# Gate logits of a mixture-of-experts layer with the gate's weight as the stationary side, in four strips of a bank

**Trace summary.** How to read it: one execution, slowest core, us unless ns; L and a number is a source line. 1 busy time by engine, 2 the same in 40 slices (tenths; PEclk the granted TensorE clock), 3 DMA queues, 4 the chain that set the end, 5 groups by cost and what they waited for, 6 DMA issues and landing times. The chain is left out here.

```text
span 1042.2 us, 23426 instructions
## 1 busy us (share of the span) xinstructions
PE 977.3 (94%) x9050; PEld 812.1 (78%) x9050; DVE 770.7 (74%) x1945; ACT 567.1 (54%) x1454; POOL 242.4 (23%) x214
## 2 busy tenths in 40 slices
PE   2987999999999999999999877898999999999995
PEld 2986878878888888788788546887878888888873
DVE  4799999999999999999999973886512222222498
ACT  0398797899779888788987941111002232222000
POOL 3022113122312221231223211376711111111000
PEclk9999999999999999999999988998999999999998
DMA  7825535645563466456354726834358999965596
GB/s 271 314 80 192 213 135 185 244 158 192 184 245 116 168 236 210 154 185 244 148 189 181 211 87 247 327 146 146 125 210 299 363 351 353 360 218 201 222 373 225
DMA packets 89593, 226.86 MB, mean 218 GB/s; under 512 B 12162, under 2 KB 27086, under 8 KB 78986
## 3 DMA queue, kind: packets, MB, share of 16 engines
q1 hardware_dynamic: 80944, 211.66, 56.7%
q0 software_dynamic: 7680, 13.31, 3.4%
q10 hardware_dynamic: 858, 0.40, 0.1%
HBM read 174.81 MB, written 62.65 MB: 228 GB/s over the span
## 5 line engine op out<-in xcount | busy, mean ns | idle before, releaser
L581 ACT ACTIVATE L<-L,cum_s 128x128 f32<-128x128 f32 x1024 | 310.8, 394 | 13.2 <-DMA L<-cum_rows 13.2
L1085 PE MATMUL bank<-xnT,win 128*128 128x131 f32 (+1 forms) x2304 | 275.0, 278 | 8.5 <-DMA win<-in_L_attn_W_in 7.5
L1085 PEld LDWEIGHTS bank<-xnT,win 128*128 128x128 f32 x2304 | 267.5, 193 | 14.0 <-DMA win<-in_L_attn_W_in 7.7
L591 ACT ACTIVATE L<-L 128x2048 f32<-128x2048 f32 x64 | 121.9, 1905 | 0.1
L1225 PE MATMUL bank<-wout,y 128*128 128x512 f32 x256 | 117.2, 601 | 1.9 <-DVE y L893 1.9
L741 DVE SCALAR_TENSOR_TENSOR cvx<-bank,hw,cvx 128x128 f32<-128x128 f32 x384 | 112.6, 345 | 5.1
L1898 DVE SCALAR_TENSOR_TENSOR tg<-tg,bank 128x256 f32<-128x256 f32 x32 | 13.5, 421 | 136.5 <-ACT tg L1673 136.5
L775 DVE TENSOR_TENSOR L<-L,cbm 128x2048 f32<-128x2048 f32 x48 | 110.2, 2297 | 2.8 <-ACT L L591 2.8
L497 POOL TENSOR_TENSOR L<-L,cbm 128x2048 f32<-128x2048 f32 x16 | 74.2, 4635 | 99.2 <-ACT L L591 99.2
L1225 PEld LDWEIGHTS bank<-wout,y 128*128 128x128 f32 x256 | 47.7, 192 | 54.8 <-issue 52.5
L1181 PE MATMUL bank<-L,xd 128*32 128x128 f32 x2048 | 81.2, 277 | 0.0
(11 more groups left out here) (250 smaller groups left out, 1573.6 us busy)
## 6 DMA issues: line engine op xcount, KB each, us to landing
L<-cum_rows SPq DMA_DIRECT2D x64, 1024.0 KB, 6.8
made_rows<-zeros SPq DMA_DIRECT2D x16, 1024.0 KB, 6.6
w1s<-in_L_ffn_w SPq DMA_DIRECT2D x32, 512.0 KB, 4.8
w3s<-in_L_ffn_w SPq DMA_DIRECT2D x32, 512.0 KB, 6.4
w2s<-in_L_ffn_w SPq DMA_DIRECT2D x32, 512.0 KB, 7.2
w1s<-made_rows SPq DMA_DIRECT2D x16, 1024.0 KB, 7.8
slot_rows<-zeros SPq DMA_DIRECT2D x16, 520.0 KB, 3.8
win<-slot_rows SPq DMA_DIRECT2D x32, 260.0 KB, 5.3
```

Of the source, the lines that this page charges most:

```text
L581: ins = nc.scalar.activation(row, row, ACT.Relu, scale=-1.0, bias=cum_s[:, n % 2, q * PH + h:q * PH + h + 1])
L591: nc.scalar.activation(L[:, q, :, :], L[:, q, :, :], ACT.Exp, scale=-1.0).then_inc(l_rd[q], 1)
L1085: ins = nc.tensor.matmul(into[:, t * wide:(t + 1) * wide], win[:, k, c0 + t * P:c0 + (t + 1) * P], xnT[:, n % 2, k, HALO - halo:HALO + P], ...
```

**Starting point.**

| | before |
|---|---|
| median of 3 runs | 1046.2 us (1044.15 to 1050.19) |
| the profiled execution | 1043.96 us, span 1042.2 us |
| PE busy / PEld busy | 977.3 us (94%) / 812.1 us (78%) |
| DVE, ACT, POOL busy | 770.7, 567.1, 242.4 us |
| L1963, the logits in the second half | 112 passes |
| L1629, an eviction of 128x512 by ScalarE | 597 ns |

**Task.**

```python
logits = x @ gate_w.T                      # (2048, 512) @ (512, 32)
scores = sigmoid(logits); sc = scores + gate_bias
# of 4 groups of 8 experts the two with the largest sum of their best two scores,
# and in those the 4 best experts of every token; weights scores / sum * 2
topk_idx, topk_w = ...
out = moe(x, topk_idx, topk_w, w1, w2, w3)           # 32 experts, at most 128 rows each
shared = silu(x @ shared_gate) * (x @ shared_up) @ shared_down
return x + out + shared
```

**Modification.** The gate's weight becomes the stationary side, and the turned tokens move. Each of the four products over 128 inputs writes its own 32 partitions of bank 6, without summing. ScalarE copies a batch's bank to `parts`, and four products with `parts` as weights and `stack` (four 32x32 unit matrices above one another) as the moving side add the four strips and turn them back into tokens by experts. The tanh then reads them as before. One operation of VectorE makes `stack`, and v_set's counts go up by one. In TensorE's order the sums of batches 0, 1 and 2 stand behind a turn or a down projection; in batch 3 down(4) moves ahead of up(5), and the sums stand between them.

```diff
--- before.py
+++ after.py
@@ -1289,8 +1289,8 @@
                 for c in range(TURNED):
                     wait(e_xnT, c + 1)
                     for k in range(KH):
-                        nc.tensor.matmul(bank[6][:, c * EXPERTS:(c + 1) * EXPERTS], early.xnT[:, c, k, :],
-                                         early.gwT()[:, k, :], start=(k == 0), stop=(k == KH - 1))
+                        nc.tensor.matmul(bank[6][k * EXPERTS:(k + 1) * EXPERTS, c * P:(c + 1) * P],
+                                         early.gwT()[:, k, :], early.xnT[:, c, k, :], start=True, stop=True)
 
             def early_gate():
 
@@ -1328,6 +1328,7 @@
         tri = sb("m_tri", [P, P], BF16)
         ones = sb("m_ones", [P, P], BF16)
         low = sb("low", [P, GROUPS, GROUPS])
+        stack = sb("stack", [P, EXPERTS])
         spare_i = sb("spare_i", [P, 1], I32)
         spare_f = sb("spare_f", [P, 1])
         first_i = sb("first_i", [P, BATCH, EXPERTS], I32)
@@ -1381,6 +1382,8 @@
         te = tg[:, 1, 0:F]
         ae = tg[:, 1, F:2 * F]
 
+        parts = w2s[:, NBUF // 2].rearrange("p a f -> p (a f)")[:, 0:BATCH * P]
+
         def hTe(e):
             return hT[:, 1, KF * (e % 2):KF * (e % 2) + KF, :]
 
@@ -1427,7 +1430,7 @@
         g_set = sem("g_set"); consts = sem("mconsts")
         v_set = sem("v_set"); v_own = sem("mv_own"); g_own = sem("mg_own")
 
-        xnT_ps = sem("m_xnT_ps"); lg_ps = sem("lg_ps"); cnt_ps = sem("cnt_ps"); g_ps = sem("g_ps"); gu_ps = sem("gu_ps")
+        xnT_ps = sem("m_xnT_ps"); part_ps = sem("part_ps"); part_rd = sem("part_rd"); lg_ps = sem("lg_ps"); cnt_ps = sem("cnt_ps"); g_ps = sem("g_ps"); gu_ps = sem("gu_ps")
         dn_ps = sem("dn_ps"); xeT_ps = sem("xeT_ps"); gue_ps = sem("gue_ps"); dne_ps = sem("dne_ps")
 
         var_rd = sem("m_var_rd"); sel_rd = sem("sel_rd"); base_rd = sem("base_rd"); place_rd = sem("place_rd")
@@ -1617,6 +1620,11 @@
                 nc.scalar.activation(xnT(c), bank[0][:, :].rearrange("p (k t) -> p k t", t=P),
                                      ACT.Copy).then_inc(xnT_rd, 1)
 
+            def take_parts(b):
+                on.wait_ge(part_ps, b + 1)
+                on.wait_ge(lg_ps, b)
+                nc.scalar.activation(parts[:, :], bank[6][:, :], ACT.Copy).then_inc(part_rd, 1)
+
             def tanh_logits(b):
                 on.wait_ge(lg_ps, b + 1)
                 on.wait_ge(sel_rd, b)
@@ -1631,25 +1639,29 @@
             take_xnT(2)
             tanh_gate(0)
             take_xnT(3)
+            take_parts(0)
+            take_xnT(4)
             tanh_logits(0)
-            take_xnT(4)
             tanh_gate(1)
             take_xnT(5)
             take_xnT(6)
             take_xnT(7)
             tanh_gate(2)
+            take_parts(1)
+            take_xnT(8)
             tanh_logits(1)
-            take_xnT(8)
             take_xnT(9)
             take_xnT(10)
             tanh_gate(3)
             take_xnT(11)
+            take_parts(2)
             tanh_logits(2)
             take_xnT(12)
             tanh_gate(4)
             take_xnT(13)
             take_xnT(14)
             take_xnT(15)
+            take_parts(3)
             tanh_logits(3)
             for c in range(5, EARLY):
                 tanh_gate(c)
@@ -1705,7 +1717,7 @@
             def normed(b):
 
                 on.wait_ge(rstd_rd, b)
-                on.wait_ge(v_set, 12)
+                on.wait_ge(v_set, 13)
                 for c in range(BATCH * b, BATCH * b + BATCH):
                     nc.vector.tensor_scalar(rows_of(c, 1)[:, 0, 0:HID], x2c(c), mv[:, c, 0:1], rstd[:, c:c + 1],
                                             ALU.subtract, ALU.mult).then_inc(xn_rd, 1)
@@ -1823,6 +1835,8 @@
                 nc.vector.tensor_tensor(bx[:, c % 4, :], bank[down_bank(c)][:, :], bx[:, c % 4, :], ALU.add)\
                     .then_inc(pre_rd, 1)
 
+            nc.vector.tensor_reduce(stack[:, :], ident[:, :].rearrange("p (k e) -> p e k", e=EXPERTS), AX.X, ALU.add)\
+                .then_inc(v_set, 1)
             nc.vector.tensor_copy(tri[:, :], tri_f[:, :]).then_inc(v_set, 1)
             nc.vector.memset(ones[:, :], 1.0).then_inc(v_set, 1)
             nc.vector.memset(base[:, :], 0.0).then_inc(v_set, 1)
@@ -1836,9 +1850,9 @@
             nc.vector.tensor_copy(spare_f[:, :], spare_i[:, :]).then_inc(v_set, 1)
             nc.vector.tensor_copy(first_f[:, :, :], first_i[:, :, :]).then_inc(v_set, 1)
             nc.vector.tensor_copy(rowno[:, :], rowno_i[:, :]).then_inc(v_set, 1)
-            dve.wait_ge(v_set, 17)
+            dve.wait_ge(v_set, 18)
             nc.vector.memset(goes_on[:, :, 0:1], 0.0).then_inc(v_set, 1)
-            dve.wait_ge(v_set, 18)
+            dve.wait_ge(v_set, 19)
             spread_of(1)
             normed(1)
             choose_groups(0)
@@ -1960,10 +1974,19 @@
                 on.wait_ge(xnT_rd, c + 1 - TURNED)
                 on.wait_ge(tl_rd, c // BATCH)
                 for k in range(KH):
-                    ins = nc.tensor.matmul(bank[6][:, j * EXPERTS:(j + 1) * EXPERTS], xnT(c)[:, k, :], gwT[:, k, :],
-                                           start=(k == 0), stop=(k == KH - 1))
+                    ins = nc.tensor.matmul(bank[6][k * EXPERTS:(k + 1) * EXPERTS, j * P:(j + 1) * P], gwT[:, k, :],
+                                           xnT(c)[:, k, :], start=True, stop=True)
                 if j == BATCH - 1:
-                    ins.then_inc(lg_ps, 1)
+                    ins.then_inc(part_ps, 1)
+
+            def add_parts(b):
+
+                on.wait_ge(part_rd, b + 1)
+                wait_set()
+                for j in range(BATCH):
+                    ins = nc.tensor.matmul(bank[6][:, j * EXPERTS:(j + 1) * EXPERTS], parts[:, j * P:(j + 1) * P],
+                                           stack[:, :], start=True, stop=True)
+                ins.then_inc(lg_ps, 1)
 
             def count(b):
 
@@ -1983,7 +2006,7 @@
                                  start=False, stop=True, skip_group_check=True).then_inc(cnt_ps, 1)
 
             def wait_set():
-                on.wait_ge(v_set, 18)
+                on.wait_ge(v_set, 19)
 
             def half(bank_no, w, c):
                 for f in range(KS):
@@ -2027,6 +2050,7 @@
             up(0)
             logits(3)
             turn_xn(4)
+            add_parts(0)
             gate(1)
             logits(4)
             turn_xn(5)
@@ -2040,6 +2064,7 @@
             gate(2)
             logits(7)
             turn_xn(8)
+            add_parts(1)
             up(2)
             logits(8)
             turn_xn(9)
@@ -2053,6 +2078,7 @@
             up(3)
             logits(11)
             down(2)
+            add_parts(2)
             turn_xn(12)
             gate(4)
             logits(12)
@@ -2066,8 +2092,9 @@
             turn_xn(15)
             gate(5)
             logits(15)
+            down(4)
+            add_parts(3)
             up(5)
-            down(4)
             gate(6)
             count(3)
             up(6)
```

**Estimate beforehand.** Bound: from 645 us, a chain of TensorE alternating with routing on VectorE and GpSimd. Terms +0.95, +0.8, -0.9, about +1.4 and about -0.5 were given as +1.8 us; slow clock added +0.8; forecast 1048.8 us, range 1044.5 to 1053.0.

**Outcome.** New time over old: 1.0042, so close to no change.

The changed kernel took 1050.37 us, median of 20 runs (1045.29 to 1059.2), against 1045.94 us, median of 20 (1042.74 to 1050.19), of the kernel before: ratio 1.0042, 95% interval 1.0027 to 1.0057, so 2.8 to 6.0 us slower. The profiled execution took 1045.29 us (span 1043.5 us) and has the lowest time of its 20; it shows the schedule, not the median.

What follows compares the result with a forecast made beforehand.

Steps and rivals of the forecast that it cites:

- what moves this point moves the end: Behind the last count: TensorE is busy almost without a break, so a shift of that count shifts the kernel's end.
- some 9 us less for TensorE, most of it not on the path: Logits of sixteen chunks: eight passes take 0.24 us instead of 0.83, saving some 9 us of TensorE, mostly off the path.
- batch 0 pays 0.95 us: Batch 0, logits to tanh: strips 0.25, eviction 0.60, sums 0.81 and hand-overs now stand in the chain, +0.95 us.
- batch 1 pays 0.8 us: Batch 1: the sums stand ahead of up(2), which the chain passes, +0.8 us.
- batch 2 is absorbed by the wait at its count: Up to the count of batch 2: everything besides the costs of batches 0 and 1 disappears in TensorE's wait there.
- behind it 1.7 us saved, 0.8 paid, and 1.4 of waiting at the count of batch 3: After batch 2's count: three chunks save 1.7 us, sums cost 0.8, and batch 3's count waits about 1.4.
- the early chunks give back 0.5 us at the barrier: Before the stage barrier: the two early chunks give back about 0.5 us, where a store lands at the same time.
- a wait at the count of batch 3 brings the slow clock once more: Projection behind batch 3's count: a wait may bring part of the slow clock (6.24 us against 3.74) again, +0.8 on average.

**Why the prediction held, and where its terms were off.**

The kernel became slower by 0.42% (2.8 to 6.0 us). The main cause is the hand-over from TensorE to VectorE: in two of the four batches the chain that sets the end goes straight through the logits, and the change put an eviction and a group of summing products there, while most of what it saved on TensorE lay in front of waits. The lesser part lies behind the count of batch 2: what three chunks save there, 0.9 us, the sums of batch 3 take back, TensorE waits besides, and the down projection moved ahead of those sums costs half a microsecond. With TensorE's waits filled with products of no use, so that both kernels ran this stage at the full clock, the time from the first up projection to the count of batch 2 rose from 60.91 to 62.53 us and from there to the count of batch 3 from 25.06 to 26.21 us: 2.8 us, and the medians, 1042.11 and 1045.34 us, differ by 3.2 us. Behind the last count hardly anything changed: from there to the end of the span it took 307.1 us in the filled kernel before and 307.2 us in the filled changed one, as the prediction had it when it said that what moves this point moves the end. Doubling the sums in the filled changed kernel made the two stretches 1.8 and 1.2 us longer again, so that work in that place is paid.

Point by point:

- Forecast, some 9 us less for TensorE, most of it not on the path: right in kind. In strips the logits of a chunk take 0.36 us, and 0.81 before; 0.24 had been forecast from rows of the Mamba half in which the next group had strips of the same form. The sums take 3.4 us. And where strips followed a projection, this took 0.1 us longer to their start, and a turn behind them 0.04 us more, as the filled traces show; by these an estimate of what a chunk saves is 0.3 us and not 0.45, some 5 us for sixteen, and about 1.6 us remain behind the sums. The weight loads fell by 8.0 us and the kernel got slower. The Trainium skill, on the page "TensorEngine Tiling (Array Packing)", section "When to Use Tiling", proposes this swap with four column tiles for a free dimension of 32. The trace agrees on the speed of the products. Its section "PSUM Bottleneck" says that tiling speeds TensorE and not the evacuation; here the evacuation of batch 0, 0.60 us, with the sums behind it, was more than the 0.45 us that its last chunk's logits saved ahead of it.
- Forecast, batch 0 pays 0.95 us: the tanh came 1.01 us after the start of its last logits in the filled kernel before and 2.26 us after it in the filled changed kernel, so 1.25 us. The eviction began 0.50 us after the strips' start, for which 0.25 had been put; the sums' passes cost 0.92 us when they follow the eviction, for which 0.81 had been put.
- Forecast, batch 1 pays 0.8 us, since the sums stand ahead of an up projection that the chain passes: about 0.7 us, by the time from the turn of chunk 8 to the choice of experts of batch 1, 9.37 us before and 10.09 after. With the waits filled and that projection at the full clock it is only 0.4 (9.34 and 9.75), and the path is another: VectorE no longer waits for the projection but 0.59 us for the tanh, for which it did not wait in the filled kernel before. These lines show it, the kernel before first:

```profile
674.35 0.22 DVE L1724 TENSOR_SCALAR score<-tl 128x128 f32<-128x128 f32 x1
```

```profile
676.14 0.41 DVE L1736 TENSOR_SCALAR score<-tl 128x128 f32<-128x128 f32 x1 [0.59 <-ACT tl L1631]
```

- Forecast, batch 2 is absorbed by the wait at its count: right. With the sums made twice only the doublings of batches 0 and 1 came through to that count, and 1.25 and 0.4 us are the whole 1.62 us by which the filled stretch up to it grew.
- Forecast, behind it 1.7 us saved, 0.8 paid, and 1.4 of waiting at the count of batch 3, so 0.5 us more: it was 1.15 us in the filled traces. The three chunks' logits took 1.4 us less, but the groups around them 0.5 more, so 0.9 was saved, and that is the term that was most mis-sized; the sums cost 0.8 and the wait with its filling 1.24 us. With the down projection put back behind the up projection this wait was gone, but TensorE then stood 0.72 us for the eviction; the stretch became 0.46 us shorter.
- Forecast, the early chunks give back 0.5 us at the barrier: not seen. Their sixteen passes end over a microsecond earlier, but from their start to the first turn of the second half it took 3.50 us before and 3.35 after. The barrier opened 3.9 us after the issue of the last store of the Mamba half before the change, and 3.8 after it.
- Forecast, a wait at the count of batch 3 brings the slow clock once more, 0.8 us on average: not seen. Behind that wait of 1.08 us the projection took 3.80 us.
- Forecast, 1048.8 us: the schedule's terms came out near their sum, 2.8 us at equal clock against 1.8 forecast, or 2.3 without the barrier's half microsecond. Batch 0 had been priced 0.3 too low and the stretch behind the count of batch 2 0.6 too low, batch 1 0.4 too high, so the errors partly cancelled. Partly luck is also the total: 0.8 us had been added for slow clock at a place where none was seen, and the median rose by 4.4 us. That it rose by 4.4 and not 2.8 may be the clock or chance: the interval begins at 2.8, and no experiment tells these apart. The granted clocks point to the clock: they average 0.977 in the 20 runs of the changed kernel and 0.979 in 35 of the kernel before, and among the 20 the slowest, 1059.2 us, has the lowest, 0.971, and the fastest, 1045.29 us, 0.980. No trace of a typical run of the changed kernel is there to show where those 1.6 us would be lost.

The form with the change in the first two batches only took 1047.31 us, and that in the last two only 1047.77 us, the second with a tanh that was 1 us late because ScalarE still evicted a turned chunk ahead of it. With intervals of 0.2% to either side these times do not rank the two parts; their traces gave 2.0 and 0.9 us.

**What to carry to other kernels.**

A cheaper form of a product is worth its saving only where the chain passes it; here what matters is how long it takes from the last logits to the tanh, and that rose by 1.25 us in batch 0 while TensorE's load fell. Price a group in a new form with what it adds to the groups around it, not by a run of its own kind: 0.24 us had been read, and the strips cost about 0.5 with their neighbours. Before splitting a product into parts that need an eviction and a second product, look in the chain of waits for the groups whose result another engine is waiting for, and keep the one-step form there. When the clock differs between two traces, compare distances between fixed points with the waits filled, not the spans: in the two filled kernels these distances gave 2.8 us, while the distances of the unfilled pair held over 2 us of clock in a single projection (6.24 and 3.80 us for the same 32 passes).

**What the runs showed of the hardware.**

The clock behind waits was worth about as much as the whole change, 3.7 us against 4.4. In the kernel before, the up projections behind waits of 4.14, 2.28 and 2.80 us took 5.25, 5.36 and 6.24 us for 32 passes, with a granted clock of 0.63 of 2.4 GHz on average in the stretch of 707 to 715 us (part of it at 1.2 GHz); with the waits filled by products of no use they took 3.84, 3.74 and 3.80 us, and the kernel 1042.11 us in place of 1045.84 (ratio 0.9961, 0.9943 to 0.998). The Trainium skill, on the page "TensorE: Matmul & The Clock Gate", section "HAM oscillation — how this bites in real kernels", describes a kernel in which TensorE falls back to the low clock in each wait for data; the filled kernels agree that the waits bring it. The changed kernel shows that it isn't certain in each execution: behind a wait of 3.22 us its projection took 3.80 us, and 6.24 us behind one of 2.80 us in the kernel before.

The strips made the groups around them longer too. With the waits filled, the gate projection ahead of a chunk's strips took 3.67 us to their start and 3.57 us ahead of the old logits, and a turn behind strips 0.58 us in place of 0.54; a projection that no logits follow took 3.57 and 3.58 us. The eight passes took 0.24 us where the next group had the same form and 0.36 us here.
